# Causal attention: the mask applied to the exponentials on VectorE, the first units placed between the last projections, the last batch through four PSUM banks

## What was changed

The mask matmul of `scores` goes, with the transposed mask that it needs. In its place VectorE writes zeros over the masked exponentials with a predicated copy of 128x512 elements (`clear_later`), and `mix` and `sums` wait for that copy. A mask of 256 KB is loaded for it with the other loads of the stage. The first two units' `max_scores` and shifts are placed between the last nine projections, whose ring has five banks now; `sums` goes ahead of `mix`. In the last batch the four spread inverses go to four PSUM banks, the output projection follows each scaled pair of feature blocks, and 28 small matmuls whose result is not used stand ahead of them.

```diff
-    RING, SLOTS, GROUP = 6, 4, 32
+    RING, SLOTS, GROUP = 5, 4, 32
...
-        mask_k = sb("mask_k", [P, P], BF16)
+        later, nothing = sb("later", [P, HG, TPB, P], I32), sb("nothing", [P, HG, TPB, P])
         loads = [(wq_s[:, :], w["wq"]), (wv_s[:, :], w["wv"]), (wo_s[:, :], w["wo"]),
-                 (sel[:, :], w["sel"]), (mask_i[:, :], w["mask"]), (spread[:, :, :], w["spread"]), (keep[:, :], w["keep"])]
+                 (sel[:, :], w["sel"]), (mask_i[:, :], w["mask"]),
+                 (later[:, :, :, :], w["later"].rearrange("p (a t q) -> p a t q", a=HG, t=TPB)), (spread[:, :, :], w["spread"]), (keep[:, :], w["keep"])]
...
-            return ps[:, 2 + i % RING, :]
+            return ps[:, (2, 3, 4, 6, 7)[i % RING], :]
+
+        def spread_bank(b, k):
+            return (PS_OUT, PS_MAX, PS_MAX + 1, PS_SC)[k] if b == B - 1 else PS_OUT
+
+        def out_bank(b):
+            return PS_SC + 1 if b == B - 1 else PS_OUT
...
+                pool.memset(nothing[:, :, :, :], 0.0)
...
+            LAST = len(items) - 9
...
-                for i in range(NG, len(items)):
+                for i in range(NG, LAST):
                     item(i)
-                pe.wait_ge(*sig["mask_ready"](1))
-                pe.transpose(ps[:, PS_MAX, :].bitcast(BF16)[:, 0:P], mask_q[:, :], core.ident16[:, :])\
-                  .then_inc(sig["mask_turned"].sem, 1)
-                for name, count in takers(len(items)).items():
-                    pe.wait_ge(*sig[name](count))
-                pe.wait_ge(*sig["k_cast"](2 * NG))
-                pe.wait_ge(*sig["mask_ready"](2))
-                pe.wait_ge(*sig["consts"](CONSTS))
...
-                            pe.matmul(ps[:, PS_SC + a, t * S:S + t * P], kT[half, n, b * S + t * P:b * S + (t + 1) * P],
-                                      qT[half, n, b * S + t * P:(b + 1) * S], start=False, stop=False,
-                                      skip_group_check=True)
-                    for a in range(HG):
-                        own = ps[:, PS_SC + a, :].rearrange("p (t q) -> p t q", t=TPB)[:, :, 0:P]
-                        last = pe.matmul(own, core.ident16[:, :], mask_k[:, :].unsqueeze(1).to_broadcast([P, TPB, P]),
-                                         start=False, stop=True, skip_group_check=True)
+                            last = pe.matmul(ps[:, PS_SC + a, t * S:S + t * P],
+                                             kT[half, n, b * S + t * P:b * S + (t + 1) * P],
+                                             qT[half, n, b * S + t * P:(b + 1) * S], start=False, stop=t == TPB - 1,
+                                             skip_group_check=True)
                     last.then_inc(sig["scores_ready"].sem, 1)
...
-                    pe.wait_ge(*sig["probs_ready"](u + 1))
+                    pe.wait_ge(*sig["masked"](u + 1))
...
+                    pe.wait_ge(*sig["masked"](first + 2))
...
-                    if k:
+                    if b == B - 1:
+                        if k == 0:
+                            pe.wait_ge(*sig["y_taken"](b))
+                            pe.wait_ge(*sig["probs_ready"](UNITS))
+                    elif k:
                         pe.wait_ge(*sig["normed"](NG // 2 * b + k))
                     elif b:
                         pe.wait_ge(*sig["y_taken"](b))
                     for i in range(2):
-                        last = pe.matmul(ps[:, PS_OUT, i * S:(i + 1) * S], spread[:, 2 * k + i, :], parts[:, :],
+                        last = pe.matmul(ps[:, spread_bank(b, k), i * S:(i + 1) * S], spread[:, 2 * k + i, :], parts[:, :],
                                          start=i == 0, stop=True, skip_group_check=True)
                     last.then_inc(sig["spread_ready"].sem, 1)
...
+                def output_last():
+
+                    b = B - 1
+                    for k in range(NG // 2):
+                        pe.wait_ge(*sig["normed"](NG // 2 * b + k + 1))
+                        for t in range(TPB):
+                            for n in (2 * k, 2 * k + 1):
+                                last = pe.matmul(ps[:, out_bank(b), t * P:(t + 1) * P],
+                                                 mixedT[:, b % 2, n, t * P:(t + 1) * P], wo_s[:, n * P:(n + 1) * P],
+                                                 start=n == t == 0, stop=n == NG - 1, skip_group_check=True)
+                    last.then_inc(sig["y_ready"].sem, 2)
+
+                pe.wait_ge(*sig["mask_ready"](1))
+                pe.wait_ge(*sig["k_cast"](2 * NG))
+                pe.wait_ge(*sig["q_taken"](takers(3 * NG)["q_taken"]))
                 max_scores(0)
+                for i in range(LAST, LAST + 3):
+                    item(i)
+                max_scores(1)
+                pe.wait_ge(*sig["consts"](CONSTS))
                 turn_shift(0)
-                max_scores(1)
+                for i in range(LAST + 3, len(items)):
+                    item(i)
+                turn_shift(1)
+                for name, count in takers(len(items)).items():
+                    pe.wait_ge(*sig[name](count))
                 scores(0)
-                turn_shift(1)
                 for u in range(UNITS):
                     b, n = u // NG, u % NG
                     max_scores(u + 2)
                     scores(u + 1)
-                    mix(u)
                     if n % 2:
                         sums(u - 1)
+                    mix(u)
                     if b and n in (2, 3, 4, 5):
                         spread_inverses(b - 1, n - 2)
                     if b and n in (6, 7):
                         output(b - 1, n - 6)
                     turn_shift(u + 2)
+                for _ in range(28):
+                    pe.matmul(ps[:, PS_TURN, 0:P], core.ident16[:, :], core.ident16[:, :], start=True, stop=True)
                 for k in range(NG // 2):
                     spread_inverses(B - 1, k)
-                for t in range(TPB):
-                    output(B - 1, t)
+                output_last()
...
+                numbered = list(enumerate(items))
+                take_queries(numbered[:LAST + 3])
                 act.wait_ge(*sig["consts"](3))
-                for u in range(2):
-                    take_shift(u)
+                take_shift(0)
+                take_queries(numbered[LAST + 3:])
+                take_shift(1)
                 exps(0)
...
+
+                def take(first, end):
+                    for i in range(first, end):
+                        kind, n, of = items[i]
+                        if kind == "q" or i < AHEAD:
+                            continue
+                        dve.wait_ge(*sig["item_ready"](i + 1))
+                        dst = kT[:, n, of * HALF:(of + 1) * HALF] if kind == "k" else v[:, of, n * HALF:(n + 1) * HALF]
+                        dve.tensor_copy(dst, bank_of(i)).then_inc(sig["kv_taken"].sem, 1)
+
+                def clear_later(u):
+                    dve.wait_ge(*sig["probs_ready"](u + 1))
+                    own = probs[:, u % SLOTS, :, :].rearrange("p a (t q) -> p a t q", q=P)[:, :, 0:3:2, :]
+                    dve.copy_predicated(own, later[:, :, :, :], nothing[:, :, :, :]).then_inc(sig["masked"].sem, 1)
...
-                    dve.tensor_tensor(own, own, ps[:, PS_OUT, :].rearrange("p (n q) -> p n q", n=2), ALU.mult)\
+                    dve.tensor_tensor(own, own, ps[:, spread_bank(b, k), :].rearrange("p (n q) -> p n q", n=2), ALU.mult)\
...
-                for u in range(2):
-                    reduce(u)
-                    make_shift(u)
+                take(0, LAST)
+                reduce(0)
+                make_shift(0)
+                take(LAST, LAST + 3)
+                reduce(1)
+                make_shift(1)
+                take(LAST + 3, len(items))
                 entry.tokens(dve)
                 for u in range(UNITS):
                     b, n = u // NG, u % NG
+                    clear_later(u)
                     reduce(u + 2)
                     make_shift(u + 2)
...
+    d["L3x_later"] = np.tile(np.tril(np.ones((P, P), np.int32), -1), (1, 4))
```

More of the change, by code:

```diff
@@ L373, in causal_attention @@
              "shift_turned shift_taken scores_ready probs_ready mixed_ready mixed_taken sums_ready inverted rest_steps "
-             "parts_ready spread_ready normed y_ready y_taken consts mask_ready mask_turned").split()
+             "parts_ready spread_ready normed y_ready y_taken consts mask_ready masked").split()
     sig = {n: core.counter("xa_" + n) for n in names}
@@ L622, in _, with take_queries @@
                     entry.take(act, k)
[L623 to L628, removed]
+                def take_queries(of):
+                    for i, (kind, n, half) in of:
+                        if kind == "q":
+                            act.wait_ge(*sig["item_ready"](i + 1))
+                            o = half * HALF
+                            for dst in (qT[:, n, o:o + HALF], q16[:, n, o:o + HALF]):
```

(3 more changed lines are left out.)

## The computation

```python
def _L3_xattn_ref(Q, K, V, WQ, WK, WV, WO):
    H, S, D_MODEL, D_HEAD = (16, 512, 128, 64)
    q = jnp.einsum('bsd,hde->bhse', Q, WQ)
    k = jnp.einsum('btd,hde->bhte', K, WK)
    v = jnp.einsum('btd,hde->bhte', V, WV)
    scale = q.shape[-1] ** (-0.5)
    scores = jnp.einsum('bhse,bhte->bhst', q, k) * scale
    ...
    causal = jnp.tril(jnp.ones((s_q, s_kv), dtype=bool))
    scores = jnp.where(causal, scores, -jnp.inf)
    wei = jax.nn.softmax(scores, axis=-1)
    out = jnp.einsum('bhst,bhte->bhse', wei, v)
    ...
    return out @ WO
```

## Baseline

| what | before |
|---|---|
| time, median of 3 runs | 1416.08 us (1413.49 to 1417.09) |
| the profiled execution: its time, its span | 1411.81 us, 1409.1 us |
| TensorE busy, whole kernel | 1197.0 us (85%) |
| VectorE busy, whole kernel | 889.6 us (63%) |
| last projection's matmuls begin | 1150.56 us |
| first exponential | 1161.03 us, 0.81 us long |
| last `sums` begins | 1278.87 us |
| output added for the last batch | 1294.81 us, 0.42 us long |
| `cut`, its four VectorE instructions | 0.28, 0.48, 0.29 and 0.48 us |
| `reduce` and `make_shift` of one unit | 1.02, 0.17 and 0.17 us |

### Profiler output for the unedited kernel

One profiled execution on the slowest core, in us unless ns is written; L12 is line 12 of the kernel. 1 busy time (PEld: TensorE's weight loads), 2 busy tenths in 40 slices (PEclk: granted clock), 3 DMA queues, 4 the chain that ended last, 5 costly groups with the idle time before them and its releaser, 6 DMA issues. The chain is left out here.

```text
span 1409.1 us, 21082 instructions
## 1 busy us (share of the span) xinstructions
PE 1197.0 (85%) x8044; PEld 677.2 (48%) x8063; DVE 889.6 (63%) x1664; ACT 523.6 (37%) x845; POOL 224.9 (16%) x146
## 2 busy tenths in 40 slices
PE   5699998956776767999999827999988789997997
PEld 4345565322222325334677513456665345666564
DVE  3675667689999996554422496854458644554455
ACT  1464222553333332343433314642237444332221
POOL 0100000119888871000000001000000200000000
PEclk9899999878788888999999957999999999998999
DMA  2701011204444434300111007001110100000110
GB/s 59 159 22 34 28 35 52 84 19 133 164 150 149 155 129 110 78 1 1 54 30 46 9 0 168 13 25 34 35 40 2 57 0 2 2 2 24 28 40 27
DMA packets 61910, 77.48 MB, mean 55 GB/s; under 512 B 6689, under 2 KB 50345, under 8 KB 61810
## 3 DMA queue, kind: packets, MB, share of 16 engines
q1 hardware_dynamic: 61810, 76.14, 18.9%
HBM read 65.90 MB, written 10.22 MB: 54 GB/s over the span
## 5 line engine op out<-in xcount | busy, mean ns | idle before, releaser
L2564 PE MATMUL ps<-mb_hc,ident 128*128 128x512 f32 x192 | 113.1, 724 | 59.5 <-DVE mb_hc L2733 59.5
L2464 POOL TENSOR_TENSOR mb_dbu<-mb_du,mb_b_row 128x1024 f32<-128x1024 f32 x64 | 149.2, 2352 | 83.0 <-DVE mb_du L2699 57.9
L1211 DVE TENSOR_REDUCE sa_mx<-ps 128x4 f32<-128x1024 f32 x96 | 116.6, 1223 | 68.7 <-PE ps L1008 67.9
L1464 DVE TENSOR_TENSOR ff_hid<-ff_gate,ps 128x512 f32<-128x512 f32 x104 | 71.5, 688 | 116.1 <-PE ps L1413 99.7
L1138 ACT ACTIVATE sa_probs<-ps 128x1024 f32<-128x1024 f32 x96 | 98.3, 1024 | 101.8 <-PE ps L1043 101.8
L1451 ACT ACTIVATE ff_gate<-ps 128x512 f32<-128x512 f32 x104 | 62.0, 597 | 194.1 <-PE ps L1409 194.1
L2654 ACT ACTIVATE ps<-mb_delta,mb_a 128x1020 f32<-128x1020 f32 x64 | 71.1, 1111 | 142.1 <-DVE ps L2726 142.1
L2726 DVE TENSOR_TENSOR_SCAN ps<-ps,mb_dbu 128x1024 f32<-128x1024 f32 x48 | 110.3, 2298 | 6.2
L1425 PEld LDWEIGHTS ps<-ff_ring,ff_hid 128*128 128x128 f32 x832 | 100.6, 192 | 23.5 <-issue 23.5
L1409 PE MATMUL ps<-x_feat,ff_ring 128*128 128x512 f32 x208 | 108.8, 605 | 0.0
L1413 PE MATMUL ps<-x_feat,ff_ring 128*128 128x512 f32 x208 | 107.9, 601 | 0.0
(11 more groups left out here) (353 smaller groups left out, 1992.8 us busy)
## 6 DMA issues: line engine op xcount, KB each, us to landing
mb_b_row<-L1a_bc SPq DMA_DIRECT2D x32, 512.0 KB, 4.9
mb_c_row<-L1a_bc SPq DMA_DIRECT2D x32, 512.0 KB, 4.0
ne_ring<-in_L1f_mats SPq DMA_DIRECT2D x8, 512.0 KB, 3.6
ff_ring<-in_L0f_units SPq DMA_DIRECT2D x18, 192.0 KB, 2.4
ff_ring<-in_L3f_units SPq DMA_DIRECT2D x18, 192.0 KB, 2.4
ff_ring<-in_L2f_units SPq DMA_DIRECT2D x16, 192.0 KB, 2.4
sa_rows<-L0x_copies SPq DMA_DIRECT2D x12, 192.0 KB, 3.9
sa_rows<-L1x_copies SPq DMA_DIRECT2D x12, 192.0 KB, 4.2
```

What stands on the lines that cost most here:

```text
L1211: dve.tensor_reduce(mx[:, u % 2, 2 * p:2 * p + 2, :].rearrange("p a t -> p (a t)"), ps[:, 2 * p:2 * p + 2, :].rearrange("p a (t k) -> p (a ...
L1464: dve.tensor_tensor(hid[:, n % 2, h, :], gate[:, n % 2, h, :], ps[:, UP + h, :], ALU.mult)\
L2464: pool.tensor_tensor(dbu[:, k % INPUTS, :], du[:, n // N, h, :], b_row[:, n % 2, :], ALU.mult)\
L2564: last = pe.matmul(ps[:, 4 + 2 * h + n, :], core.ident[:, :], hc[:, i % 2, n * HALF:(n + 1) * HALF], start=False, stop=k // 2 % N == N - 1)
```

## Forecast, written ahead of the run

TensorE was taken to set the pace in the units, busy 110.43 of 111 us. Terms of 5 + 5 - 1 + 5 = 14 us off 1416.1 gave 1402 us, 8 times in 10 between 1394 and 1409.

## On the chip

The kernel now needs 1.4% less time.

The kernel takes 1396.13 us after the change (median of 4 runs, 1394.05 to 1397.11) against 1415.89 us before in the same comparison (4 runs). The ratio is 0.9857, with a 95% interval of 0.9841 to 0.9873: 19.8 us, or 1.4%, faster.

The account below looks back on a forecast made before the run.

Parts of the forecast that it names:

- four terms: Whole kernel: units 5, start 5, load minus 1 and end 5 us, together 14 us off 1416.1.
- The units: 32 units: 10 us of mask matmuls leave TensorE's queue, the copy in VectorE's queue costs about half; gain about 5 us.
- The start: First two units: their work between the projections lets the second `scores` begin near 1157 instead of 1161.90; gain 5 us.
- The load: Before the first query projection: 256 KB more to load puts its start off by about 1 us.
- The end: First scaling to the output's add: four banks let scalings run back to back, overlapped by the projection; about 5 us less.

## Afterwards

### Why the prediction was right in direction and range, and short in size

Forecast were 1402 us, between 1394 and 1409, as a sum of four terms; measured were 1396.13 us. The kernel got 19.8 us faster where 14 were forecast, and the traces place 17.5 us of it in the attention stage. That stage works through 32 units (a batch and a pair of heads each), and its time is told here in three stretches: the start runs from the first query projection to the second unit's `scores`, the units from there to the last unit's `scores`, and the end from there to the add of the last batch's output. All stretches are from one trace of each kernel.

The main cause is that three stretches of TensorE's queue lost work or waits, each for some 6.4 to 6.8 us: put back one at a time, the mask as a matmul cost 6.8 us, the order of the start 6.4 us, and the old end (one bank, the projection behind all four scalings, no unused matmuls) 6.8 us over the three stretches together. They don't add up exactly: 20.0 us against 18.0 us from before to after in the same stretches. About half of that surplus is the old end, which with the rest of the change in place ran at a lower clock than it had before: its projection took 6.51 us instead of 5.63.

The units. The forecast was that 10 us of mask matmuls leave TensorE's queue and that half of it is lost again, 1 to 2 us in each batch behind the first, because the predicated copy that does the masking stands in VectorE's in-order queue behind the reciprocal of the sums and the cut, the four instructions that split the inverse into two bf16 parts. That mechanism held. With the copy left out the units took 3.52 us less, 2.9 of them in the second and third unit of the later batches; with the mask put back as a matmul they took 5.97 us more. So the matmuls were worth 9.5 us and the copy took back 3.5: 6.0 us net, against 5 forecast. The loss was put too high: it was 0.5 us in these two units of the second batch and 1.2 in those of the third and fourth. The forecast had VectorE at 4.3 us in each of these units, but the durations in the trace before, with 0.7 us for the copy, add up to about 3.8 with the reciprocal and 3.6 with the cut. Only the third and fourth batch have more work there, such as the add of an earlier batch's output (0.36 us).

What the units' term left out is the clock: before the change the units took 112.09 us, 1.04 more than with the mask alone put back (111.05). The second and third unit account for 1.35 us of that, at a granted clock of 0.77 before and 1.00 with the mask put back; seven later units were some 0.05 us shorter before, which gives 0.3 back.

The start. A gain of 5 us was forecast from moving the first units' work between the projections; 4.73 were measured. The reason given, waits in the turns of the first two units, was the larger half: with the waits put back but filled with matmuls that held the clock, 3.8 of 6.4 us remained lost. The other 2.6 us, half in the start and half in the units behind it, are the clock that falls after the waits, which the forecast did not have. So the size of 5 was met in part by luck: the waits alone give 3.8 us, and the clock much of the rest.

The load. Loading 256 KB more for the copy's mask was to put the first query projection off by 1 us, because the end of the loads was taken to set its start; it came 0.54 us later. In three of the seven kernels with this load it came not later at all (10.35 to 10.37 us behind the stage's first projection, and 10.37 before): in those three TensorE's own work ended last, not the loads.

The end. About 5 us were forecast from four banks and the overlap of scaling and projection; 6.28 were measured. Two things were missing. The mask matmuls of the last unit's `scores` went too, which is 0.32 us ahead of the first scaling. And the clock rose: the forecast took no account of the 28 unused matmuls; without them the end was 1.24 us longer, since TensorE then idled 2.08 us and the spread matmuls and the projection behind them ran slower (1.69 for 1.05 and 4.78 for 3.84 us). Part of the 5 us itself was the clock as well: the projection took 5.63 us before, at a granted clock of 0.66, and 3.84 us at 1.00 after, so that by an estimate from these two figures some 1.8 us of the 6.28 are TensorE's speed. How the rest divides between the four banks and the earlier projection no run separates.

So direction and range came from mechanisms that held in the main, and the sizes of two terms missed: the units gave 7.0 us for 5 and the end 6.3 for 5. Most of both misses has one reason: the terms were worked out from waits and durations of the kernel before as if TensorE's clock would stay as it was. The clock in the first units (1.04 us) and the unused matmuls at the end (1.24) account for 2.3 us of the 3.5 us that the stage gained beyond the sum; the rest is the exchange of matmul for copy, 1 us better than forecast, and the load, 0.5 us late instead of 1, less 0.3 of the start. That most of the whole gain is the clock is ruled out by the same figures: 2.6 us at the start and its units and some 1.8 at the end, of 17.5. The 2.3 us by which the medians differ more than the stage can't be placed: the other stages moved by several us between executions of the same code.

### What to carry to other kernels

Work moved from a full engine to one with room on average costs what the fuller stretches of the second engine's in-order queue say, not its average: here the predicated copy on VectorE cost TensorE little in most units and took back over a third of the gain (3.5 of 9.5 us), most of it behind the starts of the later batches. Where a chain of engines empties TensorE between two stretches, count the wait and the slower clock behind it: here the clock was 2.6 of 6.4 us at the start. An instruction that becomes ready earlier gains nothing while the next one of its queue waits for something else: the sums of the last batch came 1.1 us earlier, and VectorE then waited 0.99 us for another batch's projection. A chain that goes back and forth through one PSUM bank can be shortened by giving each step its own bank, where no other stretch needs those banks.

### What the runs showed of the hardware

A predicated copy of 128x512 fp32 elements with an int32 mask, all in SBUF, took 731 ns in the mean, somewhat more than half of the 1346 ns of one with 128x1024. 28 bf16 matmuls of 128x128, 1.73 us of TensorE, held the granted clock at 1.00 through a wait that without them was 2.08 us and was followed by a granted clock of 0.62 and then 0.77. What such a wait costs differs from kernel to kernel: over the 1.3 to 1.5 us behind a wait of 2.08 or 2.09 us ahead of the matmuls that spread the inverses, the granted clock was 1.00 in the kernel before, 0.87 with the old end put back and 0.58 without the unused matmuls. The stage's loads are issued from one queue, and one issue in each trace, the fifth or sixth, held that queue for 1.6 to 2.7 us where the others took 0.3 to 1.0. In the four kernels with 256 KB more to load where it held for 2.1 us or longer, the first query projection came 0.26 to 0.63 us later than before; in the three where it held for 1.6 to 1.9 us, not at all.
